# GpSimd adds pairs of probability tiles, so that one product with a constant sums both

### What does this kernel compute?

```python
# H, KV, D = 8 heads, 2 key/value heads, 32 features; G = 4
scores = jnp.einsum('bkgsd,bktd->bkgst', qg4, k) / jnp.sqrt(D)
attn = jax.nn.softmax(scores, axis=-1)
out = jnp.einsum('bkgst,bktd->bkgsd', attn, v)
out = out.transpose(0, 2, 1, 3).reshape(B, S, H * D) * jax.nn.silu(gate)
return out @ Wo
```

### What does the change do?

Key tiles come in 64 pairs, and 31 of them are marked. For a marked pair GpSimd adds the probabilities of the odd tile to those of the even tile, in place, in two halves of two heads; a single product with the constant then reads the even tile's buffer, at the place of the odd tile's product, and that of the even tile falls away. The first half needs the exponentials of two heads, the second those of all four, and both the even tile's product with the values. The exponential that overwrites a buffer waits for what read it last. The places of the products with the values, of the products for the maxima and of many side steps are set anew (most of these numbers are cut here).

```diff
-KEY = dict(score=(-0.18, 0.01, 0.25, 0.39), values=(0.18,), sums=(0.55,), max=(0.73,),
-           take=(0.58, 1.04, 0.79, 1.66, 2.08), row=(-1.39, -1.01), ahead=(2,))
+KEY = dict(score=(-0.18, -0.05, 0.25, 0.39), values=(0.12,), sums=(0.55, 0.55), pair=(0.72, 0.88), max=(0.48,),
+           take=(0.58, 1.04, 0.79, 1.66, 2.08), row=(-1.39, -1.14), ahead=(2,))
+
+
+
+PAIRED_BY_POOL = dict(b0=(1, 1, 1, 1, 1, 0, 0, 1, 0, 1, 1, 0, 0, 1, 0, 0),
+                      b1=(0, 1, 0, 1, 1, 1, 0, 1, 0, 1, 1, 0, 1, 0, 0, 0),
+                      b2=(0, 0, 0, 1, 1, 1, 0, 1, 0, 1, 1, 1, 0, 0, 1, 0),
+                      b3=(0, 1, 0, 0, 0, 0, 1, 0, 1, 1, 1, 0, 0, 1, 0, 0))
+
+
+def is_paired(n):
+    return PAIRED_BY_POOL[f"b{n // (KT // 2)}"][n % (KT // 2)] > 0
+
+
+def sums_upto(n):
+
+    return sum(2 - is_paired(x) for x in range((n + 1) // 2)) + (n % 2 == 0 and not is_paired(n // 2))
+
+
+def paired_upto(n):
+    return sum(is_paired(x) for x in range((n + 1) // 2))
 
 
 def attention():
@@ -197,7 +217,12 @@
     for kk in range(KT * BATCH):
         b, k = divmod(kk, KT)
         out += [(kk + KEY["score"][j], ("scores", b, k, j)) for j in range(G)]
-        out += [(kk + 1 + KEY[name][0], (name, b, k)) for name in ("values", "sums")]
+        out.append((kk + 1 + KEY["values"][0], ("values", b, k)))
+        if not is_paired(kk // 2):
+            out.append((kk + 1 + KEY["sums"][0], ("sums", b, k)))
+        elif k % 2:
+            out += [(kk + KEY["pair"][half], ("pair", b, k, half)) for half in range(2)]
+            out.append((kk + 1 + KEY["sums"][1], ("sums", b, k)))
...
-AT = dict(gru0=(-46.95, -43.2), gru1=(-43, -39.25), norm0=(-41.4, -38.65), norm1=(-38.75, -37), next=(-39.3, -37.05),
-          route=(-37.35, -34.05), fetch=(-37.6, -33.8), scatter=(-34, -30.25), experts=(-29.9, -20),
...
+AT = dict(gru0=(-46.95, -43.2), gru1=(-42.9, -39.25), norm0=(-41.4, -38.65), norm1=(-38.75, -37),
+          next=(-39.2, -36.45), route=(-37.35, -34.55), fetch=(-35.7, -32.3), scatter=(-34, -30.25),
...
-MAIN = ("scores", "values", "sums", "max", "row", "place", "take_out")
-LATER = dict(act=0, vec=0, pool=0, sp=4.4)
-LAGS = dict(vec=dict(up=0, evac=0), act=dict(up=0, evac=0))
+MAIN = ("scores", "values", "sums", "pair", "max", "row", "place", "take_out")
+LATER = dict(act=0, vec=0, pool=0, sp=5)
+LAGS = dict(vec=dict(up=0, evac=0), act=dict(up=0, evac=0.07))
...
             elif name == "sums":
                 b, k = which
-                if k % NT == 0:
+                if k % NT == is_paired((b * KT + k) // 2):
                     n = b * GCS + k // NT
                     hold(("sums", n), (DEN,), "den_taken", n + 1)
...
                 def sums(b, k):
                     gc, t = divmod(k, NT)
                     n = b * GCS * NT + k
-                    pe.wait_ge(s["prob_made"], G * (n + 1))
-                    if t == 0:
+                    both = is_paired(n // 2)
+                    if both:
+                        pe.wait_ge(s["pair_made"], 2 * paired_upto(n))
+                    else:
+                        pe.wait_ge(s["prob_made"], G * (n + 1))
+                    if t == both:
                         claim("sums", b * GCS + gc)
                     for j in range(G):
-                        mm = pe.matmul(ps[j * HD:(j + 1) * HD, DEN], twos[:], prob[n % NP][:, j],
-                                       start=t == 0, stop=t == NT - 1)
+                        mm = pe.matmul(ps[j * HD:(j + 1) * HD, DEN], twos[:], prob[(n - both) % NP][:, j],
+                                       start=t == both, stop=t == NT - 1)
                     mm.then_inc(s["den_mm"], 1)
 
                 def project_out(b, c):
...
                     if n >= NP and j == 0:
-                        act.wait_ge(s["pv_mm"], n - NP + 1)
-                        act.wait_ge(s["den_mm"], n - NP + 1)
+                        m = n - NP
+                        act.wait_ge(s["pv_mm"], m + 1)
+                        if is_paired(m // 2) and m % 2:
+                            act.wait_ge(s["pair_made"], 2 * paired_upto(m))
+                        else:
+                            act.wait_ge(s["den_mm"], sums_upto(m + is_paired(m // 2)))
                     act.activation(prob[n % NP][:, j], ps[:, bank["score", n * G + j]], ACT.Exp, scale=SCALE)\
                        .then_inc(s["prob_made"], 1)
 
                 def take_out(b, gc, part):
                     n = b * GCS + gc
                     if part == 0:
-                        act.wait_ge(s["den_mm"], NT * (n + 1))
+                        act.wait_ge(s["den_mm"], sums_upto(NT * (n + 1) - 1))
...
+                def pair(b, k, half):
+
+                    n = b * KT + k
+                    hs = slice(half * G // 2, (half + 1) * G // 2)
+                    pool.wait_ge(s["pv_mm"], n)
+                    pool.wait_ge(s["prob_made"], G * n + (half + 1) * G // 2)
+                    to = prob[(n - 1) % NP][:, hs]
+                    pool.tensor_tensor(to, to, prob[n % NP][:, hs], ALU.add).then_inc(s["pair_made"], 1)
+
...
-                own = dict(norm_apply=norm_apply, dense_up=dense_up, scatter=scatter, gather=gather)
+                own = dict(norm_apply=norm_apply, pair=pair, dense_up=dense_up, scatter=scatter, gather=gather)
```

More of the change, by code:

```diff
@@ L240 @@
-LAST = dict(third0=(18.1, 20.6), route0=(26.8, 31.4), fetch0=(20.15, 27.45), dense0=(32.55, 35.65),
-            fourth0=(40.05, 43.75), third1=(33.2, 34.5), route1=(34.35, 35.75), fetch1=(33.6, 34.3),
-            dense1=(36.85, 37.9), fourth1=(44.85, 51.05))
+AT = dict(gru0=(-46.95, -43.2), gru1=(-42.9, -39.25), norm0=(-41.4, -38.65), norm1=(-38.75, -37),
+          next=(-39.2, -36.45), route=(-37.35, -34.55), fetch=(-35.7, -32.3), scatter=(-34, -30.25),
+          experts=(-29.9, -20), gather=(-19.4, -16.35), second0=(-17.05, -15.65), second1=(-15.9, -14.35),
+          qkv=(-15.85, -9.95), heads=(-14.75, -7.35), ogate0=(0.85, 2.65), ogate1=(4.1, 6.9), third0=(30.25, 34.15),
+          third1=(34.35, 36.85), route2=(36.25, 38.75), scatter2=(37.65, 45), fetch2=(43.15, 45.95),
+          experts2=(44.85, 56.85), gather2=(58.4, 62.4), fourth0=(61.9, 67.75), fourth1=(65.85, 68))
@@ new lines @@
+SECOND = dict(gru0=(-34.9, -30.65), gru1=(-29, -24.75), norm0=(-25.5, -21.1), norm1=(-20.45, -16.55),
+              next=(-9.05, -8.15), route=(-17.2, -16.7), fetch=(-3.7, -1.25), scatter=(-14.45, -13.2),
+              experts=(-3.2, 10.25), gather=(11.35, 14), second0=(15.15, 16.7), second1=(15.7, 18.9),
+              qkv=(16.2, 21.95), heads=(17.4, 24.5), ogate0=(32.1, 36.05), ogate1=(30.55, 32.2))
+FIRST = dict(banks=(-21.1, 1), fetch0=(-73.9, -69.85), fetch1=(-50.15, -48.3), row=(-3, -1.95), gru0=(-70.3, -62.25),
+             norm0=(-63.65, -59.1), route0=(-58.75, -51.7), dense0=(-54.75, -39.55), second0=(-39.5, -36.1),
+             qkv0=(-36.55, -34.25), heads0=(-35, -30), max0=(-28.15, -15.8), gru1=(-47.85, -43.85),
+             norm1=(-41.25, -39.35), route1=(-38.65, -35.95), dense1=(-38.9, -22.9), second1=(-21.15, -18.95),
+             qkv1=(-19.55, -14.35), heads1=(-16.15, -9.5), max1=(-9.3, -4), next=(-45.7, -37.85),
+             pack0=(-43.05, -17.5), pack1=(1.25, 13.55))
@@ L245, in spaced @@
+LAST = dict(third0=(18.1, 20.6), route0=(25.95, 30.55), fetch0=(22.4, 27.2), dense0=(32.45, 35.55),
+            fourth0=(40.95, 43.15), third1=(33.2, 34.5), route1=(34.35, 35.75), fetch1=(35.75, 36.45),
+            dense1=(39.6, 39.95), fourth1=(43.7, 51.8))
 def spaced(units, window, at=0, count=1, of=0):
@@ L446, in build_network @@
             qkv_mm qkv_made ogate_mm ogate_act gT_made rope_done stack_act stack_vec heads_turned headT_made
-            max_mm max_red max_neg mrow_turned mrow_made mrow_placed
+            max_mm max_red max_neg mrow_turned mrow_made mrow_placed pair_made
             dense_back_mm dense_xT_made dense_logit dense_exp dense_weighed dense_up_mm dense_act dense_gate dense_part dense_down_mm dense_taken
```

### Where does the old version spend its time?

One profiled execution on the slowest core, in us unless ns is written; L12 is line 12 of the kernel. 1 busy time (PEld: TensorE's weight loads), 2 busy tenths in 40 slices (PEclk: granted clock), 3 DMA queues, 4 the chain that ended last, 5 costly groups with the idle time before them and its releaser, 6 DMA issues.

```text
span 1186.9 us, 18412 instructions
## 1 busy us (share of the span) xinstructions
PE 1067.2 (90%) x6234; PEld 617.6 (52%) x6234; DVE 806.6 (68%) x2081; ACT 617.6 (52%) x1316; POOL 268.6 (23%) x266
## 2 busy tenths in 40 slices
PE   2989956999999989998999889998999988999997
PEld 1555644766345446664565346664564433565475
DVE  4587875667788875675867886775657877564563
ACT  1346533454477544455766445445775544656543
POOL 2333315000500050315000650414004105001300
PEclk8899975999899999999999899999999999999999
DMA  4123202654100032554331233554331002344121
GB/s 123 40 65 117 88 18 71 205 164 141 41 1 1 18 116 69 155 160 144 93 93 49 61 118 89 170 156 135 85 104 45 17 9 81 111 132 134 46 78 30
DMA packets 96212, 106.07 MB, mean 89 GB/s; under 512 B 12400, under 2 KB 74744, under 8 KB 96120
## 3 DMA queue, kind: packets, MB, share of 16 engines
q1 hardware_dynamic: 89464, 92.18, 26.6%
q0 software_dynamic: 6144, 12.60, 3.6%
q10 hardware_dynamic: 512, 0.13, 0.1%
HBM read 84.29 MB, written 26.22 MB: 93 GB/s over the span
## 4 chain that ended last, share of the span: by engine, by line
PE 60%; DVE 16%; issue 9%; POOL 8%; ACT 4%; DMA 3%; SPq 0%; ACTq 0%; DVEq 0%; POOLq 0%
PE ps L771 7%; PE ps L718 7%; PE ps L800 6%; PE ps L663 6%; PE ps L811 6%; PE ps L787 6%; POOL y L1455 5%; PE ps L729 5%; PE ps L673 4%; DVE mpart L1345 4%; PE ps L755 3%; POOL xs_rows L1437 2%; DVE rden L1374 2%; ACT xt L879 2%; PE ps L738 1%
## 5 line engine op out<-in xcount | busy, mean ns | idle before, releaser
L1345 DVE TENSOR_REDUCE mpart<-ps 128x1 f32<-128x512 f32 x512 | 343.5, 685 | 148.2 <-PE ps L771 145.9
L999 ACT ACTIVATE prob<-ps 128x512 f32<-128x512 f32 x512 | 290.0, 596 | 203.9 <-PE ps L787 201.2
L771 PE MATMUL ps<-kT,qT 96*128 96x512 f32 x512 | 247.1, 487 | 17.2 <-DVE mpart L1345 16.6
L787 PE MATMUL ps<-qT,kT 97*128 97x512 f32 x512 | 203.4, 426 | 1.5 <-ACT prob L999 1.5
L771 PEld LDWEIGHTS ps<-kT,qT 96*128 96x128 f32 x512 | 100.0, 196 | 162.9 <-DVE mpart L1345 117.5
L1455 POOL DMA_INDIRECT y<-ys_rows,slot x96 | 91.8, 956 | 295.4 <-DMA ys_rows<-ys 160.0
L811 PE MATMUL ps<-prob,twos 128*32 128x512 f32 x1024 | 141.2, 624 | 0.0
L800 PE MATMUL ps<-prob,val 128*32 128x512 f32 x1024 | 139.8, 619 | 0.0
L1437 POOL DMA_INDIRECT xs_rows<-xt,slot x96 | 93.6, 975 | 187.7 <-DVE slot L1256 137.2
L718 PEld LDWEIGHTS ps<-xsT,w 128*128 128x128 f32 x828 | 109.0, 196 | 28.3 <-issue 22.8
L718 PE MATMUL ps<-xsT,w 128*128 128x128 f32 x828 | 114.8, 283 | 1.5 <-issue 0.7
(11 more groups left out here) (183 smaller groups left out, 1322.3 us busy)
## 6 DMA issues: line engine op xcount, KB each, us to landing
w<-packed SPq DMA_DIRECT2D x69, 384.0 KB, 3.7
w<-packed SPq DMA_DIRECT2D x69, 321.0 KB, 3.5
xs<-xs_rows SPq DMA_DIRECT2D x30, 256.0 KB, 4.5
ys_rows<-ys SPq DMA_DIRECT2D x30, 256.0 KB, 4.5
x_seq<-in_xT SPq DMA_DIRECT2D x4, 512.0 KB, 4.3
w<-in_up SPq DMA_DIRECT2D x16, 128.0 KB, 2.3
w<-in_gate_up SPq DMA_DIRECT2D x16, 128.0 KB, 2.4
w<-in_down SPq DMA_DIRECT2D x16, 128.0 KB, 2.7
```

Of the source, the lines that this page charges most:

```text
L771: pe.matmul(ps[:, to], qT[0:3 * HD, (b * GCS + m // MU) % NQS, j, t % TPC * P:(t % TPC + 1) * P], kT[0:3 * HD, b % 2, g, chunk(c)], start= ...
L787: pe.matmul(ps[:, to], kT[:, b % 2, group_and_chunk(gc)[0], t * P:(t + 1) * P], qT[:, (b * GCS + gc) % NQS, j], start=True, stop=True).the ...
L999: act.activation(prob[n % NP][:, j], ps[:, bank["score", n * G + j]], ACT.Exp, scale=SCALE)\
L1345: vec.tensor_reduce(mpart[:, g, j, t, c:c + 1], ps[:, bank["max", b, m]], AX.X, ALU.max)\
```

### How long did it take before?

| | before |
|---|---|
| time, median (lowest to highest) | 1197.09 us (1191.77 to 1198.0) |
| time of the profiled execution | 1188.79 us |
| its span | 1186.9 us |
| mean granted TensorE clock | 0.951 |
| TensorE busy | 1067.2 us (90%) |
| VectorE busy | 806.6 us (68%) |
| ScalarE busy | 617.6 us (52%) |
| GpSimd busy | 268.6 us (23%) |
| chain that ended last | PE 60%, DVE 16%, issue 9%, POOL 8%, ACT 4%, DMA 3% |

### Faster or slower?

The edit cost 1.8% of the run time.

The kernel after takes 1216.17 us, the median of three runs from 1213.86 to 1217.9 us, against 1197.09 us before: a ratio of 1.0177, with a 95% interval of 1.0129 to 1.0225. It is 19 us slower. The profiled execution took 1216.17 us, its span is 1214.4 us and the mean granted clock 0.929 (before 0.951).

The account below looks back on a forecast made before the run. The prediction took TensorE's own work to bound the kernel: 1197.1 us less 34.2 us of products, with about 9 us given back (0.3 us for each marked pair), made 1172 us, range 1158 to 1192 us.

Parts of the forecast that it names:

- TensorE sets the pace: Around the change TensorE's own work was taken as the limit: busy 92.0 of 100 us from 600 to 700 us.
- a step of products with the constant: On TensorE, one step of four heads costs 1.10 us; 31 of 128 steps go, saving 34.2 us.
- the forecast's net saving of 25 us: 34.2 us of TensorE products saved, less about 9 us given back through late sums, a late exponential and late maxima.
- the additions lie on an engine with much idle time and cost only when they end late: 62 GpSimd additions, 2.8 us each, 172 us in all, on an engine three quarters idle; most sums ready in time.
- a way to the other side: GpSimd additions over 4 us, or VectorE slowed by a tenth: 31 stalls of 1.5 us, 46 us, about 1209 us; slower 0.09.

### Why the prediction of a faster kernel was wrong

The forecast was 1172 us, a range of 1158 to 1192 us, and a chance of 0.83 for faster; the kernel took 1216.17 us, 19 us more than before and 24 us above the range.

The main cause of the outcome is that GpSimd's additions, which read two tiles in SBUF for 2.39 us each, hold up VectorE's instructions with two operands in SBUF until they end. VectorE's busy time rose from 806.6 to 848.0 us with the same instructions. With fills on GpSimd of nearly the same total length (152 against 148 us), which read nothing, VectorE was busy 807.1 us and the kernel took 1178.44 us: the difference of 37.7 us to 1216.17 us is the price.

- That TensorE sets the pace, and that a step of products with the constant is worth 1.10 us of it, held as busy time of these products: 31.5 us of 34.2 us went. As time it was too large. In the new places, the kernel took 1190.52 us with all products and no additions, and 1171.05 us without 31 steps of products and with each addition cut down to one column, so 19.5 us. Part of the freed time became idle: TensorE's busy time fell by 28.0 us there (1073.6 to 1045.6 us), but its idle time rose by 10.1 us, from 119.1 to 129.2 us. The forecast of 1172 us comes close to the 1171.05 us of this kernel without real additions, but in part by luck: the forecast's net saving of 25 us stood there as 19.5 us from the products and 6.5 us from the places, which the forecast had at nothing.
- That the additions lie on an engine with much idle time and cost only when they end late was the step that failed. They were even shorter than estimated (2.39 against 2.8 us), one product in the whole span waited for one (2.2 us), and GpSimd's being occupied cost about 7.4 us. What was missing from the sum is that a VectorE instruction with two operands in SBUF is held while an addition runs on GpSimd: it cost 41.4 us more busy time of VectorE, and 37.7 us of the kernel's time. Idle time of GpSimd says nothing of that. The trace of the kernel before held a sign of it: a routing instruction with two operands in SBUF, whose median is 224 ns, took 1.14 us beside a multiplication on GpSimd (start, us, engine).

```profile
39.58 1.31 POOL L1428 TENSOR_TENSOR prob<-prob 128x512 f32<-128x512 f32 x1 [10.71 <-DVE prob L1185]
39.79 1.14 DVE L1139 TENSOR_TENSOR r<-r,rank 128x32 f32<-128x32 f32 x1
```

- The forecast named a way to the other side, within a chance of 0.09 for slower: VectorE slowed by a tenth of its 807 us, so that 31 pairs stall the exponentials and through them TensorE, and a time of 1209 us. It had the right engine and, in part by luck, nearly the right time. VectorE's busy time rose by 41.4 us, about half of what a tenth would be. The path was another as well: the trace puts no wait of an exponential down to an addition, while TensorE's waits for VectorE's maxima rose from 16.6 to 24.5 us. Nor is every instruction slowed by a tenth. Most are untouched, such as the 512 reductions from PSUM (685 and 686 ns), and a few are held for a whole addition, such as a subtraction of 128x128 that took 2.43 us instead of 0.28 us, and one of the routing's that took 5.34 us instead of 0.19 us and ended with the second of two additions.
- A hold of 2 us on VectorE becomes more on TensorE. The subtractions stand ahead of the turns of the heads and the reductions; one such meeting left TensorE idle for 3.73 us, and the clock was then 0.50 (1.2 GHz) for the next 6 us. Against the kernel with one column, the kernel after has 25.9 us more idle time of TensorE (155.1 against 129.2 us) and 13.7 us more busy time (1059.3 against 1045.6 us) for the same 5986 instructions.
- The forecast gave no term to the new places. Without additions they made the kernel faster by 6.5 us, 1190.52 against 1197.05 us (a ratio with a 95% interval of 0.9923 to 0.9993). They do not explain the loss: the same pairs in the old places took 1215.74 us.

The steps add up: 1197.05 - 6.5 (places) - 19.5 (products) + 7.4 (GpSimd occupied) + 37.7 (its additions rather than fills) = 1216.15 us. They add up by construction, since each is the difference of two kernels, and they hold for this order of steps: with the additions in, the places are worth 0.4 us and not 6.5 us. The kernel after was timed apart from the others, beside runs of the kernel before that gave 1197.09 us.

### What carries over to other kernels?

Before work moves to GpSimd, list the instructions of VectorE that read two tiles from SBUF and run at the same time: here each that started beside one of GpSimd's additions could be held until its end, and the price was paid by whoever waited for VectorE. Then look in the trace that you have for instructions much longer than the median of their form beside work on GpSimd. Here 148 us of additions, on an engine busy 23% of the span, cost 37.7 us more than fills of the same length, and took back more than the 19.5 us that they bought. A quick test is to replace the moved work by fills of the same length: the time that then comes back is the collision, and what stays is the occupation. Some instructions with one operand can be held by fills too, so compare VectorE's busy time as well.

### What did the runs show of the hardware?

- GpSimd's addition of 128x1024 took 2337 to 2796 ns, mean 2387 ns; a fill of 128x1024 took 0.96 us, and one of 128x512 0.53 us.
- VectorE's hold ends with the addition, not a share of it: 128x128 subtractions of 2.43 to 2.46 us against 0.28 us, and 5.34 us for an instruction of 0.19 us that started 0.6 us before two additions, beside an indirect transfer of GpSimd, and ended with the second. Why it was held before the first of them is not shown.
- The one that comes second waits, and it can be GpSimd's: an addition that started at 872.97, while a subtraction with two operands had been running since 872.86, took 2.80 us against a median of 2.37 us, and the subtraction kept its 0.69 us.
- The hold depends on the form: the 512 reductions from PSUM and the `gT<-gT,ps` with one operand in PSUM kept their mean length within 2 ns beside the same additions. The scaling of 128x512 with one operand in SBUF did not: 1.97 us beside an addition and, for its sister, 1.18 us beside a fill, against medians of 0.42 us. What sets it apart from the other forms with one operand is not shown.
- Fills on GpSimd of 152 us in all left VectorE's busy time at 807.1 us, against 805.2 us with additions of one column and 848.0 us with whole additions.
